# The broadcast of B moves from the start to the end of each position of TensorE's order in a scan stage

## What was changed

In each position u of TensorE's order the broadcast for unit u+2 is issued last, behind the tail, the sums and the front-end matmuls of the position; before, it was first. The number of instructions, their operands and the semaphores that they wait for stay the same. At the last two positions of a step, where the broadcasts of units 0 and 1 of the next step stand, it is likewise.

```diff
             def chunk(it, par, before, layer, after):
                 for u in range(UNITS):
-                    if u + LATE < UNITS:
-                        if not by_pool(u + LATE): broadcast_b(it, par, u + LATE)
-                    elif after is not None:
-                        broadcast_b(it + 1, 1 - par, u + LATE - UNITS)
                     if before is not None:
                         tail(it - 1, 1 - par, before, u, it + 1)
                     if u == LAG and before != layer:
...
                     sums(it, par, u)
                     if after is not None:
                         front_step(u, it + 1, 1 - par, it, after if after != layer else None)
+                    if u + LATE < UNITS:
+                        if not by_pool(u + LATE): broadcast_b(it, par, u + LATE)
+                    elif after is not None:
+                        broadcast_b(it + 1, 1 - par, u + LATE - UNITS)
```

## The program it belongs to

```python
def _mamba_block(seq, ...):
    h = layernorm(seq) ; xs, z = split(h @ in_w)
    xc = silu(causal_conv4(xs) + conv_b)
    dbl = xc @ xproj_w                      # dt (6), Bm (16), Cm (16)
    delta = softplus(dt @ dt_w + dt_b)
    dA  = exp(delta[..., None] * A)         # per channel and state
    dBx = delta[..., None] * Bm[:, :, None, :] * xc[..., None]
    hstates = scan(h = dA * h + dBx)        # along the pixels
    y = einsum('blds,bls->bld', hstates, Cm) + Dp * xc
    return (y * silu(z)) @ out_w
for i in range(2):
    seq = seq + _mamba_block(seq, ...)
```

## Where the time went without the edit

| what | value |
|---|---|
| median of 3 runs | 4302.26 us |
| profiled execution, its own time | 4318.78 us |
| span of that profile | 4316.9 us |
| PE busy over the span | 3717.2 us (86%) |
| DVE busy | 3137.2 us (73%) |
| POOL busy | 2755.1 us (64%) |
| 2000 to 3000 us (scan stage), PE / DVE / POOL busy | 898.0 / 895.9 / 916.8 us, granted clock 0.94 |

### One profiled run, no edit

How to read it: one execution, slowest core, us unless ns; L and a number is a source line. 1 busy time by engine, 2 the same in 40 slices (tenths; PEclk the granted TensorE clock), 3 DMA queues, 4 the chain that set the end, 5 groups by cost and what they waited for, 6 DMA issues and landing times. The chain is left out here.

```text
span 4316.9 us, 44994 instructions
## 1 busy us (share of the span) xinstructions
PE 3717.2 (86%) x10357; PEld 1508.7 (35%) x10357; DVE 3137.2 (73%) x3627; ACT 2376.2 (55%) x3630; POOL 2755.1 (64%) x1286
## 2 busy tenths in 40 slices
PE   5998899998989998999998999987398978888887
PEld 1333333333333333333333333332164434333333
DVE  4998898989988988898988888997501224444554
ACT  3565555655555555565655555662304855555555
POOL 3998999989998989999989899998000000001110
PEclk8999999999999999999999999998698988888888
DMA  4677666767666767666767666776773220000000
GB/s 127 208 217 205 211 214 196 217 202 212 210 208 202 217 201 209 213 210 202 217 202 209 208 205 206 212 216 178 196 163 92 85 60 1 30 0 29 4 26 15
DMA packets 245474, 694.67 MB, mean 161 GB/s; under 512 B 119686, under 2 KB 120776, under 8 KB 193512
## 3 DMA queue, kind: packets, MB, share of 16 engines
q1 hardware_dynamic: 242432, 691.58, 54.0%
q10 hardware_dynamic: 2824, 1.00, 0.1%
HBM read 650.19 MB, written 42.29 MB: 160 GB/s over the span
## 5 line engine op out<-in xcount | busy, mean ns | idle before, releaser
L901 POOL TENSOR_TENSOR m_c_sb<-m_hs,m_c_sb 128x1024 f32<-128x1024 f32 x768 | 1795.7, 2359 | 251.5 <-DMA m_c_sb<-bc_rows 231.5
L492 PE MATMUL m_y_ps<-m_c_sb,m_ident 128*128 128x512 f32 x3072 | 1604.0, 630 | 0.0
L804 DVE TENSOR_TENSOR_SCAN m_hs<-m_da,m_carry,m_b_ps 128x512 f32<-128x512 f32 x896 | 1113.0, 1265 | 0.2 <-POOL m_c_sb L901 0.2
L492 PEld LDWEIGHTS m_y_ps<-m_c_sb,m_ident 128*128 128x128 f32 x3072 | 603.2, 202 | 729.3 <-issue 651.5
L1805 POOL CAST t_h<-t_a 128x1024 fp8e5<-128x1024 f16 x64 | 73.2, 1143 | 1226.5 <-DVE t_a L1770 1226.5
L804 DVE TENSOR_TENSOR_SCAN m_hs<-m_b_ps,m_carry,m_inflow 128x512 f32<-128x512 f32 x640 | 809.5, 1265 | 1.0 <-POOL m_c_sb L901 0.8
L673 ACT ACTIVATE m_b_ps<-m_delta,m_scan_w 128x512 f32<-128x512 f32 x640 | 437.8, 686 | 599.4 <-DVE m_hs L804 599.4
L870 POOL TENSOR_TENSOR m_inflow<-m_du,m_inflow 128x1024 f32<-128x1024 f32 x320 | 755.0, 2359 | 1.4 <-DMA m_inflow<-bc_rows 1.4
L789 DVE TENSOR_TENSOR m_b_ps<-m_du,m_b_ps 128x512 f32<-128x512 f32 x896 | 608.6, 681 | 172.0 <-PE m_b_ps L502 158.0
L673 ACT ACTIVATE m_da<-m_delta,m_scan_w 128x512 f32<-128x512 f32 x896 | 619.1, 708 | 1.4 <-DVE m_delta L736 0.2
L502 PE MATMUL m_b_ps<-m_b_parts,m_sel 96*128 96x512 bf16 x896 | 360.8, 404 | 213.6 <-DVE m_hs L804 206.9
(11 more groups left out here) (172 smaller groups left out, 4445.5 us busy)
## 6 DMA issues: line engine op xcount, KB each, us to landing
m_c_sb<-bc_rows SPq DMA_DIRECT2D x256, 1024.0 KB, 4.7
m_c_sb<-bc_rows SPq DMA_DIRECT2D x256, 512.0 KB, 7.4
m_inflow<-bc_rows SPq DMA_DIRECT2D x192, 512.0 KB, 5.7
m_inflow<-bc_rows SPq DMA_DIRECT2D x256, 256.0 KB, 6.3
seq<-m_xr SPq DMA_DIRECT2D x32, 384.0 KB, 7.1
c_band<-band_dram SPq DMA_DIRECT2D x96, 112.0 KB, 3.3
m_xa<-in_x SPq DMA_DIRECT2D x16, 384.0 KB, 6.2
m_xr<-in_x SPq DMA_DIRECT2D x16, 384.0 KB, 3.7
```

Source lines behind the costliest of these rows:

```text
L492: last = mm(y_ps[:], ident[:], c_sb[:, QUAD * (q % C_RING) + slot, :], start=False, stop=(s == QUADS_T - 1 and slot == QUAD - 1))
L804: nc.vector.tensor_tensor_scan(hs[:, u % RING, :], factor, inflow_of, carry[:, u:u + 1], ALU.mult, ALU.add).then_inc(h_ready, 1)
L901: nc.gpsimd.tensor_tensor(c_sb[:, slot + i:slot + i + 2, :], hs[:, u % RING:u % RING + 2, :], c_sb[:, slot + i:slot + i + 2, :], ALU.mult) ...
```

## A guess before measuring

VectorE and TensorE were taken to pace each other in the scan stage. A cost of 1.7 us minus a gain of 0.6 us a step, 34 us over 31 steps, shaded to 28, gave 4330 us, range 4285 to 4365 us.

## On the chip

Slower: a run takes 6.3% more time than it did.

With the broadcast at the end of each position the kernel takes 4570.84 us (median of four runs, 4566.72 to 4582.19), against 4302.64 us before (now a median of four runs too): the ratio is 1.063, 95% interval 1.0611 to 1.065. That is about 268 us more, or 8.6 us for each of the 31 passages from one scan step to the next. The profiled execution took 4569.62 us with a span of 4567.8 us.

The account below looks back on a forecast made before the run.

Parts of the forecast that it names:

- The gain at the end of the step: At position 46, sums can run while the broadcast's slot is still taken; booked at 0.6 us a step gained.
- The delays don't add up unit by unit: From position 9 to about 31, TensorE's total work is unchanged, so the end comes later once, by 1.5 to 1.9 us.
- the stretch: Where TensorE is the late one, from the z projection at position 9 to about position 31; cost 1.7 us a step.
- 1.1 us: Net cost of a scan step, 1.7 minus 0.6 us; over 31 steps 34 us, shaded to 28 us.
- the sum at the low clock in one place: From position 9 to about 31, each broadcast comes later by at least one sum, 1.92 us for two passes.
- The rival: Scan stage: TensorE's idle time counts, earlier sums release GpSimd's loads of C; 1 us a step gained, 4271 us, chance 0.22.

## Review

### Why the prediction was wrong

The prediction was 4330 us with a range up to 4365 us; the kernel took 4570.84 us. The direction was right, and the size off by an order of magnitude: 28 us were booked, 268 us measured.

**The main cause.** The late broadcasts cost twice. They make VectorE late (it waits 16.3 us a step for them instead of 5.0 us), and a late VectorE makes TensorE stand: it now waits for VectorE's output addition (1.7 us a step), residual (1.2 us) and gating (4.3 us) and longer for the normalised input (3.1 us instead of 2.4 us). And TensorE spends more of a step at 1.2 GHz, 21.0 us instead of 10.5 us. Most of that stands right behind these waits, where in the new order a broadcast also stands behind slow matmuls: behind the wait for the normalised input, the two passes ahead of the broadcast took 1.91 us instead of the 1.02 us of the high clock. With the idle times filled by matmuls that nobody reads, which holds the granted clock at 0.98 in either order, the changed order costs 2.6% over the old one (1.0134 against 0.9876 of the kernel before); without filling it costs 6.3%. So, as an estimate from these ratios, some 110 of the 268 us are the order itself, and some 160 us TensorE's clock.

**The gain at the end of the step: it came, and a little larger.** The claim was that sums could run while the slot is still taken, but worth only 0.6 us a step, because the wait for the gating holds them back. TensorE did wait 4.3 us for the gating there instead of about 5.4 us for the slot, and the distances from scan to scan at the step's end and start (units 47, 0 and 1) got shorter by 1.3 us in sum, and by 1.6 us between the two kernels with filled idle times, where the clock is the same. No run has this gain alone.

**"The delays don't add up unit by unit": wrong.** The step of the prediction was that TensorE's total work in the stretch is the same, so that VectorE ends it later once, by 1.5 to 1.9 us. The work in instructions is the same, but TensorE does not work through: inside the stretch it waits for results of VectorE. With VectorE late, these waits came up anew, and the delay went round. With the clock high nearly all the time in both orders the change costs 3.6 us a step and not 1.1 us. The largest term there is the broadcast for unit 20 behind an out-projection (2.9 us), partly made up by the output addition, for which VectorE then no longer waits (1.2 to 1.5 us). That is a property of the stretch and not of one position: with the broadcast first again at the four positions that seemed to carry the loss, the kernel still took 4491.08 us, since the wait went to the next broadcast (3.81 us).

**The clock: left out.** The prediction priced the sum at the low clock in one place, but took the time that TensorE spends at that clock as given. A change that moves waits moves that time too. This was the larger part, 3.7 of the 6.3%. With nothing but sums ahead of the broadcast the kernel still took 4447.74 us, half of the loss (a ratio of 1.0304), and TensorE spent 16.3 us of a step at the low clock.

The Trainium skill, "TensorE: Matmul & The Clock Gate", Part 1: The HAM clock gate, "What's actually happening", says that "the default state is throttled, and activity releases the throttle". The traces agree: matmuls without a reader raised the granted clock from 0.90 to 0.98 in the changed order, and from 0.94 to 0.98 in the old one.

**The rival: did not come.** The strongest way to the other side was that earlier sums release the loads of C sooner. GpSimd's waits for those loads did shrink, from 215.1 to 53.1 us in 2600 us, but instead it waited 175.6 us for scans, 6.2 us before. So the loads of C did not limit the step in the changed order. Whether they were released sooner, or only needed later because the scans came later, no run separates.

What is not settled is the exact division. The filling stands where the two orders have their waits, and so not in the same places; it leaves 3.7 and 4.2 us of low clock in a step, and the added matmuls may delay something themselves. The 110 us of the order may therefore hold a little of the clock's share. Nor is it settled why the clock falls at each place: at the delta projections it also falls with no wait in front of them, as the last section shows.

### What to carry to other kernels

When two engines feed each other in order, put what the other engine needs first ahead of what nobody waits for; a wait moved from the start to the end of a position fills idle time only if nothing in the work now ahead of it waits for the same engine. Price a delay by following it round the loop until it comes back: ask for each matmul behind the delayed engine whether it will now wait. And wherever TensorE has gaps, read the granted clock as part of the cost; a pair of kernels with the gaps filled, one in each order, separates clock and order, up to what the filling leaves.

### What the runs showed of the hardware that was not expected

Adding matmuls made both orders faster. With 26 more a step, 806 in all, the kernel before went from 4315.21 to 4261.51 us; with 31 more a step, the changed one went from 4570.84 to 4373.79 us (from a ratio of 1.063 to 1.0134).

The clock can fall while TensorE has no idle time at all. In the kernel before nothing waits in front of the delta projections, whose operands have only 13 rows. Yet in 9 of 30 steps (all but the first and the last) the clock fell within 4 us of the start of the first of them. Here is one such step, TensorE's timeline and then the windows view (PE busy is the number behind the window's length, the granted clock the third from the end):

```profile
1331.27 1.12 PE L450 MATMUL m_front<-m_dts,m_front_w 13*128 13x512 f32 x2
1332.32 0.39 PE L502 MATMUL m_b_ps<-m_b_parts,m_sel 96*128 96x512 bf16 x1
1332.55 1.02 PE L492 MATMUL m_y_ps<-m_c_sb,m_ident 128*128 128x512 f32 x2
1333.50 2.57 PE L450 MATMUL m_front<-m_dts,m_front_w 13*128 13x512 f32 x4
1336.00 3.78 PE L492 MATMUL m_y_ps<-m_c_sb,m_ident 128*128 128x512 f32 x4
```

```profile
1324.00:1334.50 10.50, 10.50 (x27) 4.03 (x26) 10.28 (x12) 7.51 (x14) 9.15 (x5) 1.00 0.78 193
1335.00:1341.00 6.00, 6.00 (x9) 2.14 (x8) 3.32 (x5) 5.14 (x8) 3.91 (x2) 0.50 1.02 220
```

TensorE was busy for the whole 10.5 us up to the fall. Within 5 us at this place the clock fell in 19 of 30 steps with the broadcasts of positions 34 and 35 alone moved (still no wait), in 13 of 30 behind a wait of 0.58 us (with four broadcasts put back), and in 30 of 30 behind a wait of 1.23 us (all broadcasts moved). Behind the longer wait of 1.69 us for the output addition it fell in 23 of 30 steps, and at unit 22, right behind it, a step has 2.8 us of low clock on average. So the length of the last wait alone doesn't say whether the clock falls. What makes it fall at the delta projections, no run here separates.
